# Attention in passes of two heads on row tiles of TensorE, with the value products ahead of each unit

## The chip, the cores and the metric

The kernel is one program that runs on all 8 cores of a Trainium2 chip. Each pair of cores computes one of four sequences, and each core of the pair stores its half of the tokens. The metric is the device time of the slowest core, in microseconds. The profile pages show that slowest core, here core 5.

## The reference, cut to what matters

The model has four layers of blocks on `[4, 1024, 128]` activations. The other blocks (a wave attention, scans, convolutions, mixtures of experts, a gated linear attention) are left alone. The softmax attention that the change rewrites is computed four times: once in `_L0_ffn_ref`, which is called for two layers, once in `_L2_attn_b_ref`, and once, with a causal mask, in `_L3_attn_a_ref`.

```python
qkv = h @ w_qkv + b_qkv
q, k, v = ...                      # 16 heads of 8
scores = jnp.einsum('bqhd,bkhd->bhqk', q, k) / np.sqrt(DK)
attn = jax.nn.softmax(scores, axis=-1)
o = jnp.einsum('bhqk,bkhd->bqhd', attn, v).reshape(B, S, D)
x = x + o @ w_o + b_o
```

A core has one sequence of 1,024 tokens, so each head has 1,024 x 1,024 scores. In the causal one, keys after the query are masked.

## The kernel before, in words

`attention_inputs` makes q and k, splits each number into three bf16 parts and stores them by heads to DRAM (`scratch`). `attention_stacks` loads them back as stacks: a head's 48 rows of parts of q, and of k, in a half of the 128 partitions, 64 rows for each half, so that one product of bf16 stacks gives scores of nearly float32 precision. Rows 32 to 37 (`MAXROW` to `BEYOND`) are kept free: in the q stack they take minus the maximum of each query's scores in three bf16 parts, in the k stack they hold ones, and so the score product subtracts the maximum by itself. The q stack holds two heads in its two halves (r = 0 and 1), and there are two such pairs in a group of four heads. The k stack has two copies, one for each r, in which the other head's rows are zero, so every score product contracts all 128 rows with one head in them.

`attention` runs over 8 steps (`it`): 4 groups of four heads, and in each group two halves of 512 queries. A step has 8 tiles of 128 keys (`kt`; 4 in the first half when causal) and two pairs, which are its 16 units. For each unit:

- TensorE (`scores`, L1396): two products 128 x 512 into one of two buffers `s_ps`; keys lie on the partitions.
- ScalarE (L1520): one exponential 128 x 1024 of both, into one of four slots of `prob`.
- TensorE (`values`, L1412): once for both pairs, four products of 9 columns (8 of v and a one for the sum) in float32, each to its own 32 partitions of `o_ps`.

The maxima are computed ahead of that with products of their own, queries on the partitions (`maximum`, L1360): 64 of them for a group, each 128 x 512 into a ring of three banks, and VectorE reduces each (L1541). When the 32 of a step are done, VectorE takes their negative (L1560), GpSimd splits it into three parts (L1309 to L1315; VectorE when causal), TensorE turns them to rows (`turn`, L1380, into a buffer of `s_ps`) and ScalarE copies the rows into the q stack (`rows`, L1487). The scores of the step wait for that. The first 32 maxima of an attention go through seven banks, split between ScalarE (L1505) and VectorE (L1537), before any score. A step's output is finished while the next one runs, by a tail of three: `sums` (L1422) with a reciprocal, `spread` (L1431) with a multiplication, `project` (L1438) with an addition; each takes a bank of the ring.

Nothing is scheduled by a planner: each engine runs its instructions in the order of this code. The order on TensorE before is:

```python
for n, (kt, pair) in enumerate(units(half)):
    now = range(issued(it, n), issued(it, n + 1))
    ...
    scores(it, n)
    for m in now[ahead:]:
        maximum(m, m + tails(it, n))
    if pair == 1 and kt % VALUES == 0:
        ...
                values(it, kt - back)
```

so the value products of a tile of keys stand behind the scores and maxima of the next tile. `bank_free` makes a maximum wait until VectorE has read the bank of three uses before.

## Time and profile before

| | us |
|---|---|
| median of 3 runs | 2457.53 |
| lowest and highest of them | 2456.61 to 2461.72 |
| the profiled execution, device time | 2462.39 |
| its span on the slowest core (core 5) | 2460.7 |
| spans of the eight cores | 2432.1 to 2460.7 |
| busy in the span: TensorE, VectorE, ScalarE, GpSimd | 2005.2, 1650.2, 1198.0, 372.7 |
| first matmul of the four attentions | 241.7, 698.8, 1670.2, 2011.2 |

The span is from the first to the last instruction. "PE" is TensorE's matmuls, "PEld" its weight loads, "DVE" VectorE, "ACT" ScalarE, "POOL" GpSimd, "SP" the engine that issues DMAs. A busy time counts overlapping matmuls once; matmuls are pipelined, so a busy PE is not one at its peak. "PEclk" is the TensorE clock granted, as a share of 2.4 GHz: 1.00 is 2.4 GHz and 0.50 is 1.2 GHz.

### The profile page before, as it was taken

The numbers are of one execution on the slowest core, as the hardware profiler recorded it, in microseconds if no ns is written. First come the engines' busy times: TensorE is split into PE (matmuls) and PEld (weight loads), VectorE is DVE, ScalarE is ACT, GpSimd is POOL, SyncE is SP. The second block draws the span as 40 slices with busy tenths as digits, with TensorE's granted clock in tenths as the row PEclk, the third lists the DMA queues.
The fourth block names the chain that finished last, engine by engine and source line by source line (L and its number), as shares of the span: only waits on it lengthen the run. The fifth ranks groups of instructions, "written<-read, shape, count | busy, mean of one in ns | idle before, by whom it ended". The sixth has DMA issues, their size and how long they took to land. (4 is left out here: it accounts for less than half of the span.)

```text
span 2460.7 us, 29215 instructions; the slowest of 8 cores (2432.1 to 2460.7 us)
## 1 busy us (share of the span) xinstructions
PE 2005.2 (81%) x10285; PEld 1016.6 (41%) x10285; DVE 1650.2 (67%) x2424; ACT 1198.0 (49%) x1620; POOL 372.7 (15%) x450
## 2 busy tenths in 40 slices
PE   2677999888879998986768787867999768989767
PEld 2453233366423325734325363542332534347335
DVE  5763988377478855947976475567884748738466
ACT  2884666654246675443224341435666425455304
POOL 2000031100000000005533030020000301114203
PEclk7787999899789998987789898998999989889878
DMA  1002400010020001112212020041000240004242
GB/s 27 1 1 65 125 14 14 1 56 14 1 78 14 14 1 40 31 32 86 103 43 70 1 71 28 3 108 38 14 14 1 70 132 14 14 1 138 42 106 74
DMA packets 104885, 104.54 MB, mean 42 GB/s; under 512 B 52884, under 2 KB 73364, under 8 KB 104228
## 3 DMA queue, kind: packets, MB, share of 16 engines
q1 hardware_dynamic: 104740, 102.68, 15.0%
q8 instruction: 82, 1.34, 0.2%
q14 instruction: 63, 0.52, 0.1%
HBM read 88.17 MB, written 14.02 MB: 42 GB/s over the span
## 5 line engine op out<-in xcount | busy, mean ns | idle before, releaser
L1520 ACT ACTIVATE a_prob<-a_s_ps 128x1024 f32<-128x1024 f32 x480 | 453.7, 980 | 242.7 <-PE a_s_ps L1396 238.9
L1541 DVE TENSOR_REDUCE a_halves<-a_ring 128x1 f32<-128x512 f32 (+3 forms) x848 | 518.8, 659 | 77.0 <-PE a_ring L1360 62.2
L1360 PE MATMUL a_ring<-stacks_k,stacks_q 128*128 128x512 bf16 (+3 forms) x901 | 309.3, 380 | 24.4 <-DVE a_running L1537 13.9
L1396 PE MATMUL a_s_ps<-stacks_q,stacks_k 128*128 128x512 bf16 x960 | 274.0, 370 | 11.1 <-ACT a_prob L1520 10.6
L649 ACT ACTIVATE m_held_high<-m_held 128x512 fp32r<-128x512 f32 (+1 forms) x251 | 157.7, 631 | 188.9 <-PE m_out_ps L563 75.1
L1412 PE MATMUL a_o_ps<-a_prob,v 128*9 128x512 f32 (+1 forms) x1920 | 239.5, 580 | 2.0 <-ACT a_prob L1520 1.1
L1360 PEld LDWEIGHTS a_ring<-stacks_k,stacks_q 128*128 128x128 bf16 x901 | 88.8, 99 | 258.1 <-DVE a_halves L1541 139.1
L814 DVE TENSOR_TENSOR m_held<-m_held,m_wide 128x512 f32<-128x512 f32 x144 | 139.2, 995 | 36.3 <-DMA m_wide<-m_in_dram 36.3
L518 POOL TENSOR_TENSOR m_held_low<-m_held,m_held_high 128x512 fp32r<-128x512 f32 (+1 forms) x83 | 124.3, 1505 | 204.9 <-ACT m_held_high L649 204.7
L1396 PEld LDWEIGHTS a_s_ps<-stacks_q,stacks_k 128*128 128x128 bf16 x960 | 85.3, 100 | 127.5 <-ACT a_prob L1520 41.3
L561 PE MATMUL m_out_ps<-m_held_high,L_wd_high 128*128 128x512 f32 x240 | 102.8, 428 | 42.1 <-DVE m_held_low L518 29.3
L2027 PE MATMUL s_ps<-s_hc,s_ident 128*128 128x512 f32 x128 | 83.1, 792 | 51.2 <-DVE s_hc L2079 51.0
L561 PE MATMUL m_gate_ps<-m_h_high,L_wa_high 128*128 128x512 f32 x240 | 100.7, 419 | 0.0
L562 PE MATMUL m_gate_ps<-m_h_low,L_wa_high 128*128 128x512 f32 x240 | 99.0, 413 | 0.0
L563 PE MATMUL m_gate_ps<-m_h_high,L_wa_low 128*128 128x512 f32 x240 | 98.3, 410 | 0.0
L562 PE MATMUL m_out_ps<-m_held_low,L_wd_high 128*128 128x512 f32 x240 | 98.0, 408 | 0.0
L563 PE MATMUL m_out_ps<-m_held_high,L_wd_low 128*128 128x512 f32 x240 | 97.7, 407 | 0.0
L166 POOL MEMSET n_eps<- 128x1 f32 x21 | 1.7, 99 | 572.8 <-POOLq L31 493.2
L219 ACT ACT_TABLE_LOAD x19 | 24.4, 1283 | 128.9 <-PEq L31 128.9
L2047 ACT ACTIVATE s_decay<-dl,s_a_col 128x1024 f32<-128x1024 f32 x32 | 36.6, 1148 | 100.2 <-DVE s_hs L2068 100.2
L519 DVE SCALAR_TENSOR_TENSOR m_held_low<-m_held,m_held_high 128x512 fp32r<-128x512 f32 x128 | 85.3, 687 | 0.0
L2756 PE MATMUL w_turn_ps<-w_ident,w_weight 128*128 128x128 f32 (+3 forms) x336 | 58.1, 327 | 30.0 <-DVE w_weight L3035 29.8
(590 smaller groups left out, 3663.9 us busy)
## 6 DMA issues: line engine op xcount, KB each, us to landing
m_wide<-m_in_dram SPq DMA_DIRECT2D x160, 128.0 KB, 3.0
m_wide<-m_in_dram SPq DMA_DIRECT2D x64, 256.0 KB, 3.4
s_cb<-scan_rows SPq DMA_DIRECT2D x11, 1024.0 KB, 5.4
heads<-i_part SPq DMA_DIRECT2D x12, 384.0 KB, 3.3
heads<-i_part SPq DMA_DIRECT2D x36, 128.0 KB, 3.1
l_vs<-l_v_rows SPq DMA_DIRECT2D x16, 256.0 KB
l_gs<-l_g_rows SPq DMA_DIRECT2D x16, 256.0 KB, 7.9
stacks_q<-heads SPq DMA_DIRECT2D x26, 128.0 KB, 2.7
```

Of the source, the lines that this page charges most:

```text
L518: return engine.tensor_tensor(held_low[0:part, u % HELD, :], whole, high, ALU.subtract)
L519: return engine.scalar_tensor_tensor(out=held_low[0:part, u % HELD, :], in0=whole, scalar=0.0, in1=high, op0=ALU.max, op1=ALU.subtract)
L561: nc.tensor.matmul(to, high, x_high, start=start, stop=False)
L562: nc.tensor.matmul(to, high, x_low, start=False, stop=False)
L563: return nc.tensor.matmul(to, low, x_high, start=False, stop=stop)
L649: nc.scalar.activation(held_high[0:part, u % (EARLY + 1), :], held[0:part, u % HELD, :], ACT.Copy if glu else ACT.Relu).then_inc(s.high, 1)
L814: V.tensor_tensor(held[:, u % HELD, :], held[:, u % HELD, :], wide_rows[:, k % WIDE, :], ALU.mult).then_inc(s.hid, 1)
L1360: mm = nc.tensor.matmul(bank(use + i)[:, 0:keys], qs[:, g, pair, q * 128:(q + 1) * 128], ks[:, g, r, pair, kh * TB:kh * TB + keys], start= ...
L1396: mm = nc.tensor.matmul(s_ps[:, use % 2, r, off:TB], ks[:, g, r, pair, kt * 128:(kt + 1) * 128], qs[:, g, pair, half * TB + off:(half + 1) ...
L1412: mm = nc.tensor.matmul(o_ps[32 * j:32 * j + DH + 1, off:TB], v_all[:, 4 * G + j, kt, :], prob[:, (first_step(it) + kt) % 4, 2 * pair + r, ...
L1520: nc.scalar.activation(prob[:, step % 4, 2 * pair:2 * pair + 2, off:TB], s_ps[:, use % 2, :, off:TB], ACT.Exp, scale=SCALE).then_inc(s.s_r ...
L1541: V.reduce_max(halves[:, q // 4, 2 * (j % 2 * 4 + q % 4) + j // 2, kh:kh + 1], ring[:, use % 3, 0:keys], AX.X).then_inc(s.ring_read, 1)
```

## The change

It rewrites `attention`, and the stacks that feed it:

- The k stack has one copy. Head r = 0 lies on rows 0 to 63 and head r = 1 on rows 64 to 127, in both stacks, and every score or maximum product contracts 64 rows of one head. The products of r = 0 and of r = 1 are on different row tiles of TensorE. The rows for the maxima are 3 for each head, at 32 and at 96.
- A step becomes two passes (`h`), one for each pair of heads; a pass has one unit for each tile of keys (8; 4 in the first half when causal). Each pass has its own 16 maxima (8 when causal, first half), its own nmax, split, turn and rows, which are 16 chains instead of 8.
- The maxima run one pass ahead instead of one step and 10 more (24 when causal). The first 16 go in pairs through `s_ps`, and VectorE alone reduces two banks at a time (`first_maxima`); 4 more follow before the first turn. ScalarE's copies and the scans are gone.
- In a unit TensorE does a maximum of r = 1, a score of r = 0, a maximum of r = 0, a score of r = 1. `prob` has 12 slots of one unit.
- Value products (four heads at once, as before) need both passes of a step: the first half of the tiles is multiplied in the second pass of the step, in every other unit, the second half in the next step's first pass. In the last step they follow at a distance of one unit. They stand ahead of the unit's maxima and scores.
- The tail of a step stands behind units 2, 4 and 6 of the second pass of the next step. GpSimd's causal mask is done for each unit of two heads.

```diff
-    k = ctx.enter_context(nc.sbuf_tensor(f"{name}_k", [128, SLOTS_OF_STACK, 2, 2, SEQ], BF16))
+    k = ctx.enter_context(nc.sbuf_tensor(f"{name}_k", [128, SLOTS_OF_STACK, 2, SEQ], BF16))
...
-                to = k[64 * r:64 * r + 64, slot, r] if z else q[64 * r:64 * r + 64, slot]
+                to = (k if z else q)[64 * r:64 * r + 64, slot]
...
+    def empty(sp, slots, done):
+        count = slots.stop - slots.start
+        for r in range(2):
+            at = 64 * r + MAXROW
+            sp.dma_start(q[at:at + PARTS, slots].rearrange("p g e (c t) -> p (g e c) t", t=TB),
+                         zero[0:PARTS].unsqueeze(1).to_broadcast([PARTS, 2 * count * SEQ // TB, TB])).then_inc(done, 16)
...
+    WARM, FILL, SLOTS_OF_PROB = 2, 4, 12
+    STEPS = 2 * GROUPS
+    PASSES = 2 * STEPS
...
+    def maxima(half, pair):
+        todo = []
+        for kh in range(2):
+            for q in reversed(range(4 * half, 4 * half + 4)):
+                keys = min(TB, (q + 1) * 128 - kh * TB) if causal else TB
+                todo += [(half, pair, r, q, kh, keys) for r in (1, 0) if keys > 0]
+        return todo
+    group_maxima = [m for half in range(2) for pair in range(2) for m in maxima(half, pair)]
+    NM, M0 = len(group_maxima), len(maxima(0, 0))
+    late_from = min(k for k, (_, _, _, q, kh, _) in enumerate(group_maxima) if kh or q >= 4)
...
+    START = M0 + 4
+    def issued(h, n):
+        lo, hi, at, share = START, maxima_through(1) + 2, n, turn_at(0)
+        if h or n > turn_at(0):
+            before = h if n > turn_at(h) else h - 1
+            lo, hi = (maxima_through(min(i, PASSES - 1)) + 2 for i in (before + 1, before + 2))
+            share = units(before) - turn_at(before) + (turn_at(before + 1) if before + 1 < PASSES else 2)
+            at = n - turn_at(before) if before == h else n + units(before) - turn_at(before)
+        done = lo + (hi - lo) * at // share
+        return min(done - done % 2, ALL)
...
+    values_at = collections.defaultdict(list)
+    for it in range(STEPS):
+        count = steps(it % 2)
+        if it == STEPS - 1:
+            for kt in range(count - 1):
+                values_at[2 * it + 1, kt + 1].append((it, kt))
+            continue
+        for kt in range(count // 2):
+            values_at[2 * it + 1, 2 * kt + 1].append((it, kt))
+        apart = min(2, units(2 * it + 2) // (count // 2))
+        for kt in range(count // 2, count):
+            values_at[2 * it + 2, apart * (kt - count // 2)].append((it, kt))
+    tails_at = collections.defaultdict(list)
+    for it in range(STEPS - 1):
+        h = 2 * it + 3
+        at = [(h, 2), (h, 4), (h, 6)] if units(h) == 8 else [(h, 1), (h, 3), (h + 1, 1)]
+        for where, kind in zip(at, ("sums", "spread", "project")):
+            tails_at[where].append((kind, it))
...
+                rows = slice(64 * r, 64 * r + 64)
                 diagonal = causal and kh == q // 4
-                for i in range(beside):
-                    r, pair = divmod(group_maxima[k + i][0], 2)
-                    mm = nc.tensor.matmul(bank(use + i)[:, 0:keys], qs[:, g, pair, q * 128:(q + 1) * 128],
-                                          ks[:, g, r, pair, kh * TB:kh * TB + keys], start=True, stop=not diagonal,
-                                          skip_group_check=True)
-                    if not diagonal:
+                mm = nc.tensor.matmul(bank_of(m)[:, 0:keys], qs[rows, g, pair, q * 128:(q + 1) * 128],
+                                      ks[rows, g, pair, kh * TB:kh * TB + keys], start=True, stop=not diagonal,
+                                      skip_group_check=True)
+                if not diagonal:
+                    if m >= M0:
                         mm.then_inc(s.ring, 1)
-                if diagonal:
-                    for i in range(beside):
-                        nc.tensor.matmul(bank(use + i)[:, keys - 128:keys], ident_bf[:], mask_q[:],
-                                         start=False, stop=True, skip_group_check=True).then_inc(s.ring, 1)
+                    elif m % 2:
+                        mm.then_inc(s.early, 1)
...
+                for q in range(4):
+                    for r in range(2):
+                        rows = slice(64 * r + MAXROW, 64 * r + MAXROW + PARTS)
+                        mm = nc.tensor.matmul(s_ps[rows, use % 2, 0, q * 128:(q + 1) * 128],
+                                              nparts[:, h % 2, 2 * q + 1 - r, :], ident_bf[:],
                                               start=True, stop=True, skip_group_check=True)
                 mm.then_inc(s.sc, 1)
...
+                mm = nc.tensor.matmul(s_ps[:, use % 2, r, off:TB], ks[rows, g, pair, n * 128:(n + 1) * 128],
+                                      qs[rows, g, pair, half * TB + off:(half + 1) * TB],
+                                      start=True, stop=True, skip_group_check=True)
+                if r == 1:
+                    mm.then_inc(s.sc, 1)
...
+            for m in range(0, START, 2):
+                maximum(m)
+                maximum(m + 1)
+                mask_pair(m)
+                keep_warm(2)
+            turn(0)
             keep_warm(FILL)
-            for it in range(STEPS):
-                half = it % 2
-                for n, (kt, pair) in enumerate(units(half)):
-                    now = range(issued(it, n), issued(it, n + 1))
-                    ahead = 1 if not causal and (pair == 0 or n == len(units(half)) - 1) else 0
-                    for m in now[:ahead]:
-                        maximum(m, m + tails(it, n))
-                    scores(it, n)
-                    for m in now[ahead:]:
-                        maximum(m, m + tails(it, n))
-                    if pair == 1 and kt % VALUES == 0:
-                        for back in range(VALUES, 0, -1):
-                            if kt:
-                                values(it, kt - back)
-                            elif it:
-                                values(it - 1, steps(1 - half) - back)
...
+            for h in range(PASSES):
+                for n in range(units(h)):
+                    now = range(issued(h, n), issued(h, n + 1), 2)
+                    for it, kt in values_at[h, n]:
+                        values(it, kt)
+                    for m in now[0:1]:
+                        maximum(m)
+                    scores(h, n, 0)
+                    for m in now[0:1]:
+                        maximum(m + 1)
+                    scores(h, n, 1)
+                    for m in now[0:1]:
+                        mask_pair(m)
+                    for m in now[1:]:
+                        maximum(m)
+                        maximum(m + 1)
+                        mask_pair(m)
+                    for kind, it in tails_at[h, n]:
+                        if kind == "sums":
+                            sums(it)
+                        elif kind == "spread":
+                            spread(it)
                         else:
-            for back in range(VALUES, 0, -1):
-                values(STEPS - 1, steps(1) - back)
+                            project(it)
+                    if n == turn_at(h) and h + 1 < PASSES:
+                        turn(h + 1)
+            values(STEPS - 1, steps(1) - 1)
```

What it moves on TensorE, at the two places that matter below. First, in the first attention, the boundary between two steps. L1360 and L1396 (now L1380 and L1427) are maxima and scores, L1412 (L1444) value products, L1380 with `a_nparts` (L1411) a turn. Before:

```order
L1412 MATMUL a_o_ps<-a_prob,v 9x512 x4
L1360 MATMUL a_ring<-stacks_k,stacks_q 128x512
L1396 MATMUL a_s_ps<-stacks_q,stacks_k 128x512 x2
L1360 MATMUL a_ring<-stacks_k,stacks_q 128x512
L1380 MATMUL a_s_ps<-a_ident_bf,a_nparts 6x128 x8
L1396 MATMUL a_s_ps<-stacks_q,stacks_k 128x512 x2
L1360 MATMUL a_ring<-stacks_k,stacks_q 128x512 x2
L1412 MATMUL a_o_ps<-a_prob,v 9x512 x4
```

Now, at the boundary between the first and the second pass of a step:

```order
L1411 MATMUL a_s_ps<-a_ident_bf,a_nparts 3x128 x8
L1380 MATMUL a_ring<-stacks_k,stacks_q 128x512
L1427 MATMUL a_s_ps<-stacks_q,stacks_k 128x512
L1380 MATMUL a_ring<-stacks_k,stacks_q 128x512
L1427 MATMUL a_s_ps<-stacks_q,stacks_k 128x512
L1380 MATMUL a_ring<-stacks_k,stacks_q 128x512
L1427 MATMUL a_s_ps<-stacks_q,stacks_k 128x512
L1380 MATMUL a_ring<-stacks_k,stacks_q 128x512
L1427 MATMUL a_s_ps<-stacks_q,stacks_k 128x512
L1444 MATMUL a_o_ps<-a_prob,v 9x512 x4
L1380 MATMUL a_ring<-stacks_k,stacks_q 128x512
```

Two units of maxima and scores, one of each pass, now stand between the turn and the value products; these are the first of the step (`kt` 0), they wait for the exponential of the unit just ahead of them, and the next maximum is behind them.

Second, the end of the first attention, where no maxima are left. Before:

```order
L1396 MATMUL a_s_ps<-stacks_q,stacks_k 128x512 x2
L1412 MATMUL a_o_ps<-a_prob,v 9x512 x4
L1396 MATMUL a_s_ps<-stacks_q,stacks_k 128x512 x4
L1412 MATMUL a_o_ps<-a_prob,v 9x512 x4
L1396 MATMUL a_s_ps<-stacks_q,stacks_k 128x512 x4
L1412 MATMUL a_o_ps<-a_prob,v 9x512 x8
```

Now:

```order
L1444 MATMUL a_o_ps<-a_prob,v 9x512 x4
L1427 MATMUL a_s_ps<-stacks_q,stacks_k 128x512 x2
L1473 MATMUL a_ring<-a_on,first_f_wo 128x512
L1444 MATMUL a_o_ps<-a_prob,v 9x512 x4
L1427 MATMUL a_s_ps<-stacks_q,stacks_k 128x512 x2
L1444 MATMUL a_o_ps<-a_prob,v 9x512 x4
```

A unit's value products now stand ahead of the next unit's scores, where two units' scores stood between them.

## Rows read from the trace of the kernel before

**Rows 1.** Cores, the slowest: its span and mean granted clock.
```profile
core 5: 2460.7 us, clock 0.897
```

**Rows 2.** Windows, first attention: stretch, length, busy PE, PEld, DVE, ACT, POOL, PEclk, DMA, GB/s.
```profile
300.00:360.00 60.00, 59.28 (x354) 20.30 (x354) 51.86 (x85) 40.54 (x42) 16.87 (x19) 1.00 0.05 14
```

**Rows 3.** Timeline, one tile of keys: start, duration of the merged row, engine, line.
```profile
343.71 1.04 PE L1412 MATMUL a_o_ps<-a_prob,v 128*9 128x512 f32 x8
344.68 0.39 PE L1360 MATMUL a_ring<-stacks_k,stacks_q 128*128 128x512 bf16 x1
344.91 0.59 PE L1396 MATMUL a_s_ps<-stacks_q,stacks_k 128*128 128x512 bf16 x2
345.11 2.58 DVE L1541 TENSOR_REDUCE a_halves<-a_ring 128x1 f32<-128x512 f32 x4 [0.28 <-PE a_ring L1360]
...
345.54 1.94 ACT L1520 ACTIVATE a_prob<-a_s_ps 128x1024 f32<-128x1024 f32 x2 [0.87 <-PE a_s_ps L1396]
...
346.51 1.04 PE L1412 MATMUL a_o_ps<-a_prob,v 128*9 128x512 f32 x8
```

**Rows 4.** Timeline, from one step's copied rows to the next one's.
```profile
339.90 1.01 ACT L1487 ACTIVATE stacks_q<-a_s_ps 6x1024 bf16<-6x1024 f32 x1
...
361.86 0.18 DVE L1560 TENSOR_REDUCE a_nmax<-a_halves 128x16 f32<-128x32 f32 x1
...
362.98 0.23 POOL L1315 TENSOR_TENSOR a_nparts<-a_nrest,a_nparts 128x16 bf16<-128x16 f32 x1
...
364.70 0.61 PE L1380 MATMUL a_s_ps<-a_ident_bf,a_nparts 128*6 128x128 bf16 x8
365.64 1.01 ACT L1487 ACTIVATE stacks_q<-a_s_ps 6x1024 bf16<-6x1024 f32 x1
```

**Rows 5.** Timeline, VectorE, fifteen maxima back to back.
```profile
2020.60 9.05 DVE L1541 TENSOR_REDUCE a_halves<-a_ring 128x1 f32<-128x512 f32 x15
```

**Rows 6.** Timeline, TensorE, two parts of a tail and what follows each.
```profile
351.18 0.95 PE L1422 MATMUL a_ring<-a_sum_rows,a_o_sb 128*128 128x4 f32 x8
...
351.99 0.59 PE L1396 MATMUL a_s_ps<-stacks_q,stacks_k 128*128 128x512 bf16 x2
...
360.94 1.02 PE L1438 MATMUL a_ring<-a_on,first_f_wo 128*128 128x512 f32 x2
...
361.80 0.59 PE L1396 MATMUL a_s_ps<-stacks_q,stacks_k 128*128 128x512 bf16 x2
```

**Rows 7.** Timeline, first attention: first and last exponentials, last value products.
```profile
271.16 3.77 ACT L1520 ACTIVATE a_prob<-a_s_ps 128x1024 f32<-128x1024 f32 x4 [3.40 <-PE a_s_ps L1396]
...
460.61 3.88 ACT L1520 ACTIVATE a_prob<-a_s_ps 128x1024 f32<-128x1024 f32 x4 [0.49 <-PE a_s_ps L1396]
...
464.55 1.05 PE L1412 MATMUL a_o_ps<-a_prob,v 128*9 128x512 f32 x8 [0.36 <-ACT a_prob L1520]
```

**Rows 8.** Windows of TensorE: L193 (64-row products) and L1006 (128-row products), busy PE.
```profile
219.30:220.80 1.50, 1.31 (x16) 1.00 0.00 0
...
225.70:227.00 1.30, 1.05 (x8) 1.00 0.61 213
```

**Rows 9.** Timeline, TensorE, causal attention: same place in two steps.
```profile
2053.41 1.90 PE L1412 MATMUL a_o_ps<-a_prob,v 128*9 128x512 f32 x16
...
2090.50 0.39 PE L1360 MATMUL a_ring<-stacks_k,stacks_q 128*128 128x512 bf16 x1 [0.21 <-DVE a_halves L1541]
...
2091.18 1.03 PE L1422 MATMUL a_ring<-a_sum_rows,a_o_sb 128*128 128x4 f32 x8 [0.30 <-DVE a_halves L1541]
...
2093.29 3.27 PE L1412 MATMUL a_o_ps<-a_prob,v 128*9 128x512 f32 x16
```

**Rows 10.** Windows of TensorE, around the second place of rows 9.
```profile
2093.00:2096.00 3.00, 3.00 (x17) 0.50 0.02 5
```

**Rows 11.** Timeline, causal attention: first exponential, and a wait.
```profile
2034.60 2.00 ACT L1520 ACTIVATE a_prob<-a_s_ps 128x1024 f32<-128x1024 f32 x2 [11.06 <-PE a_s_ps L1396]
...
2117.08 0.61 PE L1360 MATMUL a_ring<-stacks_k,stacks_q 128*128 128x512 bf16 x1 [2.60 <-DMA stacks_k<-heads]
```

475 lines of the change are left out of this document (225 added, 250 removed).

## The prediction

> **What bounds the kernel now.** I read the cores first: the slowest has a span of 2460.7 us [rows 1], and the profiled execution took 2462.4, which is 4.9 above the median of the runs. The sum below is made on 2462.4; at its end 4.9 are taken off.
>
> Then the windows of the first attention: TensorE is busy 59.28 of 60 us at the full clock, VectorE 51.86 and ScalarE 40.54 [rows 2]. The timeline of one tile of keys says why: from one group of value products to the next are 346.51 − 343.71 = 2.80 us, in which VectorE works 2.58 and ScalarE 1.94 [rows 3]. TensorE's share is 8 products (4 maxima, 4 scores) at about 0.20 (0.59 for two, 0.39 for one) and 0.97 of values until the next product starts: 8 x 0.21 + 0.97 = 2.65, and 0.15 of switching and drain. TensorE is the bound, and VectorE follows 9% behind.
>
> Third, a step: from one step's copied rows to the next one's are 365.64 − 339.90 = 25.74 us [rows 4], for 8 x 2.80 = 22.4 and a tail and a turn. The chain from the last maximum to the rows (nmax 361.86, split, turn 364.70, rows 365.64) is hidden, since the maxima run ten ahead of it. So three non-causal attentions are 8 steps each of about 25.7, with a start (first matmul at 241.7, first exponential at 271.16) and an end (last values at 464.55, which wait for ScalarE) [rows 7].
>
> **The change part by part.** Latencies that I lay the new order out with: product to reduction 0.43 and second score to exponential 0.41 [rows 3]; VectorE 9.05/15 = 0.60 for one maximum [rows 5], and about 0.74 from its start until a product may use the bank (2.58/4 = 0.65 [rows 3] and a latency taken at 0.1); exponential about 1.0 (3.88/4) and 0.06 to its values [rows 7]; nmax to the end of its split 1.35, turn to rows 0.94 [rows 4]; sums 0.81 and project 0.86 on TensorE until the next product starts [rows 6], spread between nothing and these, taken at 0.5.
>
> *Row tiles.* Products of r = 0 and r = 1 contract 64 rows each and can run together. The rows nearest to this are products of 64 rows at another line: 1.31/16 = 0.082 against 1.05/8 = 0.131 for 128 rows [rows 8], a factor of 1.6 where 2 would be perfect. A step has 64 maxima and scores. At a factor of 2 they take 32 x 0.21 = 6.7, at 1.6 8.4. With values 8 x 0.97, tail 0.81 + 0.5 + 0.86 = 2.2, two turns of 0.6 [rows 4] and some drains, TensorE needs 18.8 to 20.5 us of a step, where it needed 25.7. VectorE worked 51.86 x 25.74/60 = 22.2 a step [rows 2, 4], of which 32 x 0.65 = 20.6 are maxima and 1.6 the rest; at 0.60 a maximum and with 0.5 more for the doubled chain it needs 32 x 0.60 + 2.1 = 21.3, ScalarE 16 x 1.0 + two row copies + the copy of the output = 18.5. If nothing but work counted, VectorE would bound a step at 21.3.
>
> *Values in front.* Here work is not all. A pass's first units need the rows of its own chain, and the value products of `kt` 0 stand in front of unit 1 of the second pass, right behind unit 0. They wait for the exponential of unit 0, which stands on ScalarE behind the last exponentials of the pass before, the row copy and the copy of the output. Behind the waiting values stand the maxima, so VectorE gets nothing either. I laid out a step, t = 0 at the values of `kt` 0: unit 1 until 1.4; unit 2's second pair of maxima at 2.1, since three banks make it wait for VectorE; sums until 3.5; values of `kt` 1 at 3.6; of 2 at 6.9 behind the spread; of 3 at 11.2 behind project and turn; in the next step's first pass of 4 to 7 at 12.7, 15.1, 17.6 and 20.0; last unit's products until 21.4; turn at 21.5; exponential of unit 6 until 22.6; rows until 23.7 (6 x 1024 took 1.01; now two copies, 1.0 to 2.0, taken at 1.15); exponential of unit 7 until 24.7; output copy until 25.3 (half an exponential's columns, so 0.55); exponential of unit 0 until 26.3; and the next step's values of `kt` 0. **An interval of 26.3**, against 25.7; TensorE stands from 24.2 to 26.3.
>
> *Start.* The first 16 maxima go as 8 wide reductions. Alone they would be 16 x 0.60 = 9.6, two at a time saves fixed cost, taken 9.1: from 243.5 to 252.6. Split 1.35, turn and rows 2.2, score and latency 0.6: first exponential at 256.8, 14.4 earlier [rows 7]. The first pass (no values, VectorE's 9.6 and a chain) puts the first values at 268.9. Then one interval without a tail of 23.3, five of 26.3, one of 26.1: values of the last pass's first tile at 449.8.
>
> *Last pass.* Values at a distance of one, in front of the next unit: product chain 0.97 + 0.41 + exponential 1.02 + 0.05 = 2.45 for each unit, 7 times 17.2: last values at 467.0, where they were at 464.55. Before, ScalarE bound this end at 3.88 for 4 units' worth [rows 7].
>
> So each non-causal attention is +2.4, three +7. The pairing at 1.6 instead of 2 lengthens the stretches in which TensorE sets the pace; 8.4 − 6.7 = 1.7 us of each step, a fifth of it taken as uncovered (none to all: 0 to +36): 0.35 x 21 intervals = +7.
>
> *Clock.* The same line of 16 value products took 1.90 at one place and 3.27 at another, where the clock granted was 0.50 [rows 9, 10], that is 1.2 GHz; ahead of it TensorE had waited for VectorE, 0.21 and 0.30 us among others. The change adds a wait of about 2 us in every interval. Each fall costs about 1.4; between none and one at each of 21 boundaries I take half: +15. The last pass, with TensorE waiting in every unit, could lose 0.72 x (0.97 + 0.41) x 7 = 7 more in each attention; no row decides it.
> The Trainium skill, TensorE: Matmul & The Clock Gate, section A second HAM failure mode: psum-queue depth-cycling, tells of an engine that idles briefly between groups of products while it cycles through banks, and whose clock swings between its two levels. That speaks against this change, which keeps a ring of three banks. By that rule the clock would swing in every attention, which is the second rival's time below; by rows 9 and 10 the cost is that of single falls.
>
> *Drains.* Values to scores and back left 0.15 in a tile of keys [rows 3]; the change adds some ten changes between 64 and 128 rows (turns, sums, spread, project) a step. They are in the layout at 0.05 to 0.09, mostly beside VectorE's work: nothing more in the sum, up to +0.5 x 21 = +10 for the range.
> The Trainium skill, TensorEngine Tiling (Array Packing), section Key Properties, says that changing the tiling mode drains TensorE; by that the +10 would stand in the sum, which gives 2492.
>
> *Causal attention.* Its first matmul is at 2011.2 and its first exponential at 2034.60 [rows 11]; 8 maxima instead of 40 ahead give about 2021: −14. The wait of 2.60 for the late stacks [rows 11] and a slow clock behind it, 1.4, go: −4. Four groups at +1.5 by the same stalls: +6. The last pass, with few maxima: +7. Sum −5, between −20 and +10.
>
> *Other engines.* SP issues twice as many `empty` DMAs in a load; they are small and the stacks were loaded before the first maximum, so nothing, up to +2 for an attention if the first stack comes later. GpSimd splits 16 chains of half the size: 0.23 for one piece of 16 columns [rows 4], and it is busy 16.87 of 60 [rows 2]; a chain still takes 1.35. GpSimd's masks for each unit are covered likewise.
>
> Sum: 7 + 7 + 15 − 5 = +24: 2486 on the profiled execution, 2481 on the median. I forecast 2480, its own range 2455 to 2520. A measurement of this kernel can tell about 5 us, 0.2%, from no change.
>
> **Rivals.**
> 1. *VectorE sets the pace: faster.* If ScalarE is ahead at the boundary (row copy nearer 1.0, output copy at another place), the stall shrinks and an interval goes towards VectorE's 21.3. For it: TensorE has 5 us less to do and the other two fit. Against it: maxima stand behind the waiting values, and VectorE cannot work ahead with three banks. My effective interval is 26.3 + 0.35 + 0.7 (clock) = 27.35; the break-even is at 27.35 − 24/21 = 26.2, so 25.1 laid out. At an effective 24.5 the time is 2481 − 21 x 2.85 = 2421, at the bound of 21.3 about 2355. Chance 0.27.
> 2. *The clock stays low*, in most of the attention. TensorE's 18.8 grow by the 1.72 of rows 9 to 32.3, which is 6 past the interval: 2466 (without the +15) + 126 = 2592. Chance 0.06. Against it: one fall in the rows returned.
> 3. *The row tiles don't run together*, so the change doesn't do what it says. 32 x 0.21 = 6.7 more, less the 2 that TensorE stands: +4.7 x 21 = +99, 2580. Against it: rows 8, where 64 rows were 1.6 times as fast. Chance 0.05.
> 4. *The parts cancel*: stalls as laid out, no falls, no loss in pairing; 2459. Chance 0.05.
>
> **How the numbers follow.** The forecast has 0.57. Of that 0.01 is faster, 0.03 within 0.2%, 0.53 slower. Faster: 0.27 + 0.01 = 0.28. The same: 0.05 + 0.03 = 0.08. Slower: 0.53 + 0.06 + 0.05 = 0.64. The range takes the forecast's own, the milder two thirds of rival 1 down to 2410, and up to 2535 for the clock in the last pass and the drains; left out are 0.08 of rival 1 and 0.11 of rivals 2 and 3.
>
> **What the changed profile would show.** First exponential at about 257; L1380's and L1427's products of a pair start about 0.2 apart and together; 26 to 27 us from one step's second turn to the next; L1444 at unit 1 of each second pass waits about 2 us for ScalarE; the last pass takes 2.45 us a unit, and ends near 467; the granted clock in the attentions is under 1.00 in some slices around the boundaries; TensorE is busy less than before, VectorE about as much. It is wrong if the interval is under 26, if VectorE is busy over nine tenths of the window 300 to 360, if the clock stays at 1.00 throughout or at 0.50 for long, or if the last pass goes at ScalarE's pace.

## The result, and the profile after

The change takes 2555.9 us (median of 4 runs, 2555.1 to 2606.6), the kernel before 2459.6 in the same session (4 runs, 2456.6 to 2465.5). The ratio is 1.039 with a 95% interval of 1.0363 to 1.0416: 96 us slower. Forecast were 2480 and a range up to 2535, so the sign is right and the size is missed by 76 us. In some runs the cores of one die show a lower granted clock and the time is some per cent longer (2606.6 is one); all further medians leave such runs out, by which the change has 2555.5, and so do the ratios.

The slowest core is now core 6. Below, the line of the cores [rows 1], then from the page the span, the busy times, the granted clock in 40 slices, and the groups of maxima, exponentials, values and scores.

```profile
core 6: 2554.1 us, clock 0.849
```

```profile
span 2554.1 us, 29991 instructions; the slowest of 8 cores (2542.1 to 2554.1 us)
...
PE 1967.7 (77%) x10467; PEld 943.6 (37%) x10503; DVE 1652.7 (65%) x2460; ACT 1201.0 (47%) x1604; POOL 391.2 (15%) x578
...
PEclk6687889799788988997889899988987977869988
...
L1572 DVE TENSOR_REDUCE a_halves<-a_ring 128x1 f32<-128x512 f32 (+3 forms) x904 | 542.2, 657 | 160.3 <-PE a_ring L1380 120.6
L1548 ACT ACTIVATE a_prob<-a_s_ps 128x1024 f32<-128x1024 f32 x480 | 459.3, 981 | 325.8 <-PE a_s_ps L1427 324.1
L1380 PE MATMUL a_ring<-stacks_k,stacks_q 64*128 64x512 bf16 (+3 forms) x904 | 306.9, 412 | 58.0 <-DVE a_halves L1572 55.6
L1444 PE MATMUL a_o_ps<-a_prob,v 128*9 128x512 f32 (+1 forms) x1920 | 293.4, 676 | 66.3 <-ACT a_prob L1548 62.4
L1427 PE MATMUL a_s_ps<-stacks_q,stacks_k 64*128 64x512 bf16 x960 | 302.4, 420 | 28.5 <-ACT stacks_q L1522 18.9
```

TensorE is busy less (1967.7 us, 2005.2 before), VectorE as much (1652.7, 1650.2), and the span is 93.4 longer: the time went into waiting and into a lower clock. The values (L1444) now wait 62.4 us for ScalarE, the maxima 55.6 for VectorE, and VectorE 120.6 for maxima. Mean granted clock on the slowest core: 0.849, where it was 0.897.

The window that had TensorE full and at 1.00 [rows 2], and the boundary between the two passes of a step in it:

```profile
300.00:360.00 60.00, 48.58 (x352) 12.51 (x346) 47.61 (x81) 40.22 (x46) 21.87 (x32) 0.94 0.05 14
```

```profile
341.68 0.39 PE L1411 MATMUL a_s_ps<-a_ident_bf,a_nparts 128*3 128x128 bf16 x8
...
342.81 1.19 ACT L1522 ACTIVATE stacks_q<-a_s_ps 3x512 bf16<-3x512 f32 x2
...
344.14 0.40 PE L1427 MATMUL a_s_ps<-stacks_q,stacks_k 64*128 64x512 bf16 x2 [0.69 <-ACT stacks_q L1522]
...
344.94 0.59 ACT L1530 ACTIVATE a_o_sb<-a_o_ps 128x512 f32<-128x512 f32 x1
345.42 1.03 ACT L1548 ACTIVATE a_prob<-a_s_ps 128x1024 f32<-128x1024 f32 x1
...
346.50 1.90 PE L1444 MATMUL a_o_ps<-a_prob,v 128*9 128x512 f32 x8 [1.77 <-ACT a_prob L1548]
...
348.33 0.60 PE L1380 MATMUL a_ring<-stacks_k,stacks_q 64*128 64x512 bf16 x1
...
348.97 2.49 DVE L1572 TENSOR_REDUCE a_halves<-a_ring 128x1 f32<-128x512 f32 x4 [3.51 <-PE a_ring L1380]
```

What to see: the last two units of the first pass are through TensorE, the row copies take ScalarE until 344.0, two exponentials and the output copy follow, and the values of `kt` 0 get theirs at 346.50. TensorE stood 1.77 us, and after it the same eight products take 1.90 and not 1.05: the clock fell from 2.4 to 1.2 GHz in the wait. VectorE got no maximum for 3.51 us, since the next one stands behind these values.

The three stretches of each attention, from the timelines of the slowest cores (first maximum to first values; to the first values of the last step; to the last values), in us, each rounded by itself:

| | first non-causal | second | third | causal |
|---|---|---|---|---|
| before | 31.7 + 174.8 + 15.5 = 222.0 | 31.6 + 174.8 + 15.5 = 221.8 | 32.5 + 174.8 + 15.5 = 222.8 | 29.1 + 129.9 + 13.2 = 172.3 |
| after | 27.0 + 193.4 + 22.4 = 242.8 | 27.3 + 191.4 + 23.3 = 242.0 | 27.2 + 193.5 + 22.4 = 243.1 | 21.3 + 165.3 + 25.3 = 211.9 |

So the non-causal attentions lose 20.2 to 20.8 each and the causal one 39.6, together 101; some 8 come back between them. The start got 4 to 8 shorter, the steps 17 to 35 longer, and the last step 7 to 12.

The last pass of the second attention, values only: start, busy, wait.

```profile
936.32 1.90 PE L1444 MATMUL a_o_ps<-a_prob,v 128*9 128x512 f32 x8 [1.12 <-ACT a_prob L1548]
...
940.49 1.90 PE L1444 MATMUL a_o_ps<-a_prob,v 128*9 128x512 f32 x8
...
944.04 1.90 PE L1444 MATMUL a_o_ps<-a_prob,v 128*9 128x512 f32 x8 [1.12 <-ACT a_prob L1548]
...
951.15 1.05 PE L1444 MATMUL a_o_ps<-a_prob,v 128*9 128x512 f32 x8 [1.12 <-ACT a_prob L1548]
...
953.63 1.04 PE L1444 MATMUL a_o_ps<-a_prob,v 128*9 128x512 f32 x8
...
956.20 1.05 PE L1444 MATMUL a_o_ps<-a_prob,v 128*9 128x512 f32 x8 [1.20 <-ACT a_prob L1548]
```

From 936.32 to 944.04 there are two units and the tail's sums, at 1.90 a group of values; from 951.15 on, at 1.05, a unit takes 953.63 − 951.15 = 2.48 and 2.57 us. At the low clock a unit without a tail took 3.55 (944.04 to 947.59). The layout had 2.45 for all.

The causal attention as one window, before and after (length, busy PE, PEld, DVE, ACT, POOL, granted clock), and the group of its values, before and after:

```profile
2012.04:2184.30 172.26, 153.02 (x1087) 65.98 (x1086) 123.89 (x271) 90.79 (x127) 25.84 (x39) 0.95 0.06 16
```

```profile
2069.33:2281.20 211.87, 176.37 (x1130) 53.71 (x1131) 133.76 (x307) 97.91 (x135) 32.12 (x71) 0.75 0.05 13
```

```profile
L1412 PE MATMUL a_o_ps<-a_prob,v 128*9 128x512 f32 (+3 forms) x384 | 38.6, 521 | 0.9 <-POOL a_prob L1300 0.9
```

```profile
L1444 PE MATMUL a_o_ps<-a_prob,v 128*9 128x512 f32 (+3 forms) x384 | 57.7, 661 | 10.4 <-ACT a_prob L1548 7.0 <-POOL a_prob L1303 3.2
```

TensorE is busy 23.4 us more and idle 16.2 more (35.5, was 19.3). A clock of 0.75 is half of the time at 1.2 GHz; before, with 0.95, it was a tenth. The values are the clean gauge of it, as they are the same products before and after (384 records of the profile): 57.7 us busy instead of 38.6.

### The profile page after: what moved, and what is told of

The parts are those of the page before. It is cut to its first block and busy times, and to the rows that moved or that the text cites. A ratio compares the mean times of both kernels' runs of the same rounds, so it can differ in the third digit from the quotient of the medians.

```text
span 2554.1 us, 29991 instructions; the slowest of 8 cores (2542.1 to 2554.1 us)
## 1 busy us (share of the span) xinstructions
PE 1967.7 (77%) x10467; PEld 943.6 (37%) x10503; DVE 1652.7 (65%) x2460; ACT 1201.0 (47%) x1604; POOL 391.2 (15%) x578
## 5 line engine op out<-in xcount | busy, mean ns | idle before, releaser
L1572 DVE TENSOR_REDUCE a_halves<-a_ring 128x1 f32<-128x512 f32 (+3 forms) x904 | 542.2, 657 | 160.3 <-PE a_ring L1380 120.6
L1548 ACT ACTIVATE a_prob<-a_s_ps 128x1024 f32<-128x1024 f32 x480 | 459.3, 981 | 325.8 <-PE a_s_ps L1427 324.1
L1380 PE MATMUL a_ring<-stacks_k,stacks_q 64*128 64x512 bf16 (+3 forms) x904 | 306.9, 412 | 58.0 <-DVE a_halves L1572 55.6
L1444 PE MATMUL a_o_ps<-a_prob,v 128*9 128x512 f32 (+1 forms) x1920 | 293.4, 676 | 66.3 <-ACT a_prob L1548 62.4
L1427 PE MATMUL a_s_ps<-stacks_q,stacks_k 64*128 64x512 bf16 x960 | 302.4, 420 | 28.5 <-ACT stacks_q L1522 18.9
L1380 PEld LDWEIGHTS a_ring<-stacks_k,stacks_q 64*128 64x128 bf16 x904 | 72.9, 97 | 393.2 <-DVE a_halves L1572 273.3
L814 DVE TENSOR_TENSOR m_held<-m_held,m_wide 128x512 f32<-128x512 f32 x144 | 145.7, 1040 | 30.9 <-DMA m_wide<-m_in_dram 30.6
L561 PE MATMUL m_out_ps<-m_held_high,L_wd_high 128*128 128x512 f32 x240 | 103.0, 429 | 38.4 <-DVE m_held_low L518 28.3
L1522 ACT ACTIVATE stacks_q<-a_s_ps 3x512 bf16<-3x512 f32 x128 | 75.3, 588 | 70.8 <-PE a_s_ps L1411 69.3
L1427 PEld LDWEIGHTS a_s_ps<-stacks_q,stacks_k 64*128 64x128 bf16 x960 | 69.5, 97 | 93.5 <-issue 40.6
```

The lines of the kernel that those rows point to most:

```text
L561: nc.tensor.matmul(to, high, x_high, start=start, stop=False)
L814: V.tensor_tensor(held[:, u % HELD, :], held[:, u % HELD, :], wide_rows[:, k % WIDE, :], ALU.mult).then_inc(s.hid, 1)
L1380: mm = nc.tensor.matmul(bank_of(m)[:, 0:keys], qs[rows, g, pair, q * 128:(q + 1) * 128], ks[rows, g, pair, kh * TB:kh * TB + keys], start= ...
L1427: mm = nc.tensor.matmul(s_ps[:, use % 2, r, off:TB], ks[rows, g, pair, n * 128:(n + 1) * 128], qs[rows, g, pair, half * TB + off:(half + 1 ...
L1444: mm = nc.tensor.matmul(o_ps[32 * j:32 * j + DH + 1, off:TB], v_all[:, 4 * G + j, kt, :], prob[:, slot_of[2 * it + pair, kt], r, off:TB], ...
L1548: nc.scalar.activation(prob[:, slot_of[h, n], :, off:TB], s_ps[:, use % 2, :, off:TB], ACT.Exp, scale=SCALE).then_inc(s.s_read, 1)
```

## The experiments

Two theories at the start. Q, the queue order: what costs is that maxima and scores stand behind values that wait. C, the clock: the waits are short, but each brings TensorE down to 1.2 GHz. All ratios are to the kernel before, on the same chip; the change itself is at 1.039. An interval is the time from the first values of a step to those of the next; its inner five are the second to sixth of the seven of a non-causal attention, which makes 120 over the eight cores. "A fall" is a stretch in which the granted clock goes from 2.4 to 1.2 GHz; in the change the short ones last 3 to 4 us, the long ones 9 to 10. Attention times are of the slowest core of one profiled execution, unless said otherwise.

**e1_behind.** The value products behind their unit's scores and maxima, everywhere.

```diff
-                    for it, kt in values_at[h, n]:
-                        values(it, kt)
                     for m in now[0:1]:
                         maximum(m)
...
+                    for it, kt in values_at[h, n]:
+                        values(it, kt)
                     for kind, it in tails_at[h, n]:
```

> The value products stand behind their unit's maxima and scores; nothing else differs from the change (2555.9 us). Theory Q (queue order: what costs is that maxima and scores stand behind value products that wait): at each step boundary two more maxima reach VectorE during the wait, 1.2 us x 21 = 25; the last pass goes at about 1.5 us a unit instead of 3.2, 7 x 1.7 x 3 = 36; the causal attention gives about 20 back: about 2475. Theory C (clock: the price is in falls of the granted clock, which any wait at a boundary brings): a wait is still there, so the clock still falls and the time stays above 2535.

Measured: 2439.8 us, ratio 0.988 (0.979 to 0.997), 116 faster than the change. A boundary of the second attention, and a window of 60 us there:

```profile
786.08 0.40 PE L1427 MATMUL a_s_ps<-stacks_q,stacks_k 64*128 64x512 bf16 x2 [0.62 <-ACT stacks_q L1522]
...
786.89 0.59 ACT L1530 ACTIVATE a_o_sb<-a_o_ps 128x512 f32<-128x512 f32 x1
...
787.36 1.95 ACT L1548 ACTIVATE a_prob<-a_s_ps 128x1024 f32<-128x1024 f32 x2
...
788.45 1.05 PE L1444 MATMUL a_o_ps<-a_prob,v 128*9 128x512 f32 x8 [0.80 <-ACT a_prob L1548]
...
789.42 0.39 PE L1380 MATMUL a_ring<-stacks_k,stacks_q 64*128 64x512 bf16 x1
...
789.85 1.29 DVE L1572 TENSOR_REDUCE a_halves<-a_ring 128x1 f32<-128x512 f32 x2 [1.10 <-PE a_ring L1380]
```

```profile
760.00:820.00 60.00, 51.92 (x400) 14.74 (x392) 53.89 (x94) 46.91 (x53) 5.87 (x23) 1.00 0.05 15
```

The values still wait, but 0.80 us and with a unit's maxima issued ahead of them: VectorE misses 1.10 instead of 3.51, the clock stays at 1.00 in this window, and VectorE is busy 53.9 of 60. An interval is 23.8 us instead of 27.6, in 109 of the inner 120; the others have a fall and take 24.7 to 27.8. The last passes of the non-causal attentions took 11.7 us in the three of 24 in which the clock held, and up to 17.2 in the others. Q held and undershot its size, since the clock came back with the order. The second attention takes 213.7 (242.0), the causal one 191.7 (211.9).

**e2_late.** Values in front, but later.

```diff
-            for kt in range(count - 1):
-                values_at[2 * it + 1, kt + 1].append((it, kt))
+            for kt in range(count - 2):
+                values_at[2 * it + 1, kt + 2].append((it, kt))
...
-            values_at[2 * it + 1, 2 * kt + 1].append((it, kt))
+            values_at[2 * it + 1, min(2 * kt + 2, count - 1)].append((it, kt))
...
+            values(STEPS - 1, steps(1) - 2)
             values(STEPS - 1, steps(1) - 1)
```

> Values stay in front of their unit, but in the second pass of a step they stand one unit later (units 2, 4, 6 and 7 instead of 1, 3, 5 and 7), and in the last step at a distance of two units instead of one. Theory Q: the wait for the first exponential of the second pass is gone or down to a few tenths, about 2 us x 21 = 42, and the last passes give 36, the causal one 20: 2455 to 2475. Theory C: above 2535, unless the waits go and the clock with them, in which case the granted clock in the window 300 to 360 rises from 0.94 to 1.00.

Measured: 2473.6, ratio 1.004 (1.000 to 1.008). Intervals of 24.5 where the clock holds, 26 to 28 where it falls; last passes of 15 to 16 instead of 22 to 23. The distance alone gives back 82 us of 116.

**e3_warm.** The order of the change, with the wait at the boundary filled.

```diff
-                mm = nc.tensor.matmul(s_ps[:, use % 2, r, off:TB], ks[rows, g, pair, n * 128:(n + 1) * 128],
-                                      qs[rows, g, pair, half * TB + off:(half + 1) * TB],
-                                      start=True, stop=True, skip_group_check=True)
+                for _ in range(4 if (r == 1 and n == 0 and pair and h > 1) else 1):
+                    mm = nc.tensor.matmul(s_ps[:, use % 2, r, off:TB], ks[rows, g, pair, n * 128:(n + 1) * 128],
+                                          qs[rows, g, pair, half * TB + off:(half + 1) * TB],
+                                          start=True, stop=True, skip_group_check=True)
...
+                if kt == 0 and it:
+                    pe.wait_ge(s.o_copied, it)
+                    keep_warm(4)
                 pe.wait_ge(s.s_read, score_use(2 * it + 1, kt) + 1)
...
-                if kt == 0 and it:
-                    pe.wait_ge(s.o_copied, it)
```

> The order is that of the change, but TensorE is given products without use where it waits at a step boundary: the first score of the second pass is issued four times, and four products of zeros stand between the copy of the output and the values of kt 0. Theory C: the clock stays up at the boundary, and the 0.86 us of the value products and about 1 us of the unit behind them come back: 1.8 x 21 + 10 for the causal attention = about 48, 2508. Theory Q: the waits are as long as before, and the clock is worth less than 15: 2541 to 2560.

Measured: 2535.5, ratio 1.027 (1.019 to 1.034), 20 faster. The same boundary of the second attention and its window:

```profile
786.14 0.59 ACT L1532 ACTIVATE a_o_sb<-a_o_ps 128x512 f32<-128x512 f32 x1
786.62 1.03 ACT L1550 ACTIVATE a_prob<-a_s_ps 128x1024 f32<-128x1024 f32 x1
...
787.01 0.81 PE L1355 MATMUL a_o_ps<-stacks_zero 128*128 128x512 bf16 x3 [0.63 <-ACT a_o_sb L1532]
...
787.75 1.05 PE L1446 MATMUL a_o_ps<-a_prob,v 128*9 128x512 f32 x8
...
788.74 0.39 PE L1380 MATMUL a_ring<-stacks_k,stacks_q 64*128 64x512 bf16 x1
...
789.16 2.48 DVE L1574 TENSOR_REDUCE a_halves<-a_ring 128x1 f32<-128x512 f32 x4 [2.50 <-PE a_ring L1380]
```

```profile
760.00:820.00 60.00, 49.76 (x369) 14.36 (x372) 46.88 (x81) 40.55 (x47) 5.04 (x19) 1.00 0.05 14
```

The values take 1.05, the clock is 1.00 in the window and fell at two of the boundaries between steps instead of all. An interval is 26.6 us: the layout of the prediction had 26.3 without a fall. So of the 27.5 to 29.5 in the change a short fall is 1.0 and a long one 2.9, and the other 2.8 down to the 23.8 of e1_behind are queue order. The last pass took 17.5 us in the three of 24 in which the clock held, and up to 21.7 in the others. In the causal attention the fillers cost 6.5 (218.4; 2.5 in the mean of the eight cores, 214.8 for 212.3) and its clock was 0.78. C alone is not the cause.

**e4_samerow.** Neighbours of the same row tile.

```diff
-                    scores(h, n, 0)
+                    scores(h, n, 1)
                     for m in now[0:1]:
                         maximum(m + 1)
-                    scores(h, n, 1)
+                    scores(h, n, 0)
```

(the wait and the signal of a unit move with its first and last score)

> In each unit the order is maximum r = 1, score r = 1, maximum r = 0, score r = 0 instead of alternating rows, so that only the middle two can run together: three product times of about 0.21 us instead of two. If TensorE's time sets the pace within a step, 16 units x 0.21 x 32 passes/2 in four attentions = about +75, 2630. If waits for VectorE and ScalarE set it (theory Q, and the layout of the prediction), a fifth of that or less: up to 2571.

Measured: 2605.8, ratio 1.058 (1.048 to 1.069), 50 slower than the change, between the two expectations. First, what the edit did on TensorE:

```profile
386.76 0.39 PE L1380 MATMUL a_ring<-stacks_k,stacks_q 64*128 64x512 bf16 x2
386.99 0.38 PE L1427 MATMUL a_s_ps<-stacks_q,stacks_k 64*128 64x512 bf16 x2
```

In eight of the sixteen units of a step the two maxima start together and then the two scores, though they are not neighbours in the order of the code, and nothing is lost. In most of the others the four start one by one (387.20, 387.42, 387.93 and 388.16), with a wait in between, and 0.22 is lost where the change starts two at once.

Second, the intervals. One with a short and one with a long fall, of this run and then of the change:

```profile
380.92:409.21 28.29, 24.38 (x158) 6.22 (x159) 21.83 (x37) 19.02 (x21) 2.22 (x9) 0.92 0.00 1
812.85:843.61 30.76, 27.15 (x159) 7.51 (x159) 21.99 (x37) 19.12 (x21) 2.21 (x9) 0.83 0.01 1
```

```profile
850.95:878.39 27.44, 22.31 (x159) 5.74 (x159) 21.78 (x37) 18.70 (x21) 2.22 (x9) 0.94 0.00 1
793.99:823.53 29.54, 24.98 (x159) 6.63 (x159) 21.85 (x37) 18.70 (x21) 2.22 (x9) 0.84 0.01 1
```

In the second attention an interval is 30.8 instead of 27.5, which looks like 16 units x 0.21 = 3.4. It is not: with the same kind of fall it is 28.3 for 27.4 to 27.7, and 30.5 to 30.8 for 29.5, so the product times cost 0.7 to 1.3. The rest is the clock. Falls of 10 us or more are in 97 of the 120 inner intervals, where the change has 28 long ones. Why they last longer is open.

**e5_mask, e6_behind_mask.** The causal masks ahead of the second score; in e6 with the values behind.

```diff
-                    scores(h, n, 1)
                     for m in now[0:1]:
                         mask_pair(m)
+                    scores(h, n, 1)
```

> The order of the change, but in the causal attention the two mask products of a pair of maxima stand ahead of the unit's second score, not behind it (60 pairs have masks). VectorE waited 37.3 us for these products there, 14.2 before the change. If that wait is part of what the causal attention lost (it takes 211.9 us from first maximum to last values, 172.3 before), each pair comes 0.2 to 0.4 earlier: about -12, 2544. If the causal attention lost by its clock and its boundaries: within 4 of the change.

> Values behind the unit (e1_behind) and the masks ahead of the second score. By e1_behind 2443; masks count: 2431; masks don't count: 2443 within 4.

Measured: e5 2567.8, ratio 1.043 (1.036 to 1.050), causal attention 225.5; e6 2443.4, ratio 0.993 (0.989 to 0.996), 193.0. Worse by 13.6 and by 1.3, in the mean of the eight cores by 12 and by 5. VectorE does not get its bank sooner: it waits 42.6 us for masks in e5, where it waited 37.3. A product of 128 rows now stands between the two of 64 that could have run together, and the clock of the attention went from 0.75 to 0.71; which of the two did it is not shown. The idea failed.

**e7_last.** Values behind their unit in the last pass alone.

```diff
+                    last = h == PASSES - 1
-                    for it, kt in values_at[h, n]:
+                    for it, kt in values_at[h, n] if not last else ():
                         values(it, kt)
```

(and the same loop behind the unit, for the last pass)

> Values stand behind their unit in the last pass of each attention alone, in front of it elsewhere. In e1_behind the last pass took 17 us instead of 22 to 23 (25 causal). Theory Q: 6 x 3 + 8 = 26 come back: 2530, and the rest of what e1_behind gained is the step boundaries. If the last pass is slow by its clock alone: above 2545.

Measured: 2518.1, ratio 1.024 (1.015 to 1.032), 37 faster. Last passes of 13.2 to 13.6 instead of 22.4 to 23.3, causal 16.9 instead of 25.3: 28 + 8 = 36. In e1_behind the last passes gave 26, since its clock was lower there; the other 85 of its gain in the attentions lie between the first values and the last step, at the boundaries and inside the steps.

**e8_zeros.** The causal attention with more for TensorE to do.

```diff
+                if causal and kt < steps(half) - 1:
+                    for _ in range(2):
+                        nc.tensor.matmul(o_ps[:], zero_bf[:, 0:128], zero_bf[:], start=False, stop=False,
+                                         skip_group_check=True)
                 mm.then_inc(s.pv, 1)
```

> The order of the change; in the causal attention two products of zeros, added to the output, stand behind each group of value products but a step's last, 56 groups. If its granted clock (0.75) is what costs there, it rises over 0.9 and the attention gets shorter in spite of 112 more products: 211.9 to about 195, 2540. If not, they add 56 x 0.43 = 24 or a part of it: 2560 to 2580.

```profile
2064.93:2287.16 222.23, 182.83 (x1195) 55.34 (x1211) 134.51 (x307) 97.76 (x135) 32.34 (x71) 0.82 0.05 13
```

Measured: 2566.3, ratio 1.043 (1.034 to 1.052). The clock in the causal attention rose to 0.82, not over 0.9, and it got 10 longer. 112 products at 0.21 are 24, so something came back, but less than they cost.

**e9_mask64, e10_behind_mask64.** Masks of 64 rows. The ground for it in the trace of the change, a unit of the causal attention at the full clock:

```profile
2099.32 0.39 PE L1380 MATMUL a_ring<-stacks_k,stacks_q 64*128 64x512 bf16 x1 [0.21 <-DVE a_halves L1572]
2099.32 0.39 PE L1427 MATMUL a_s_ps<-stacks_q,stacks_k 64*128 64x512 bf16 x1
...
2099.64 0.28 PE L1395 MATMUL a_ring<-a_mask_q,a_ident_bf 128*128 128x128 bf16 x2
...
2099.86 0.41 PE L1444 MATMUL a_o_ps<-a_prob,v 128*9 128x128 f32 x8
```

The mask starts 0.32 after the pair, whose 512 columns need 0.21.

```diff
-                for i in range(2):
-                    mm = nc.tensor.matmul(bank_of(m + i)[:, keys - 128:keys], ident_bf[:], mask_q[:],
-                                          start=False, stop=True, skip_group_check=True)
...
+                for part in range(2):
+                    for i in range(2):
+                        rows = slice(64 - 64 * i, 128 - 64 * i)
+                        mm = nc.tensor.matmul(bank_of(m + i)[:, keys - 128:keys],
+                                              (other_ident if part else ident_bf)[rows],
+                                              (other_mask if part else mask_q)[rows],
+                                              start=False, stop=bool(part), skip_group_check=True)
...
```

(`other_ident` and `other_mask` are the same constants with their halves of 64 rows exchanged)

> The order of the change; in the causal attention each mask is added by two products of 64 rows in the row tile of its own maximum instead of one of 128 rows (60 pairs; four short products for two). In the trace of the change a product of 64 rows starts 0.21 after a mask product of 128 columns, where before the change one of 128 rows started 0.05 after it, and a mask starts 0.32 after the pair of 512 columns, 0.10 more than its columns. Theory D (changes between 64 and 128 rows cost on TensorE): 60 x (0.16 + 0.10) = 16, less some that VectorE covers: the causal attention takes 198 to 204 us instead of 211.9, the kernel about 2546. If the causal attention lost by its clock and boundaries alone: 211 to 216.

> Values behind their unit, and masks of 64 rows. By e1_behind 2443 with 191.7 for the causal attention; by theory D 180 to 184 for it and about 2433.

The causal attention of e9 (slowest core) and of e10 (core 0):

```profile
2064.45:2274.24 209.79, 171.46 (x1258) 62.40 (x1259) 133.32 (x307) 97.77 (x135) 32.03 (x71) 0.73 0.04 12
```

```profile
1941.19:2125.15 183.96, 160.76 (x1259) 59.49 (x1259) 132.85 (x307) 98.72 (x135) 33.04 (x71) 0.79 0.05 14
```

Measured: e9 2555.6, ratio 1.043 (1.041 to 1.046), causal 209.8; in the mean of the eight cores 210.8 for the change's 212.3. So in the order of the change the masks are worth next to nothing. e10 2433.4, ratio 0.993 (0.990 to 0.995). Its slowest core has 193.2, but that core is the exception: the other seven have 182.3 to 187.1, and six of them at most 184.2, where the cores of e1_behind have 186.0 to 194.4 (means 185.4 and 191.3). That is what theory D said for this order, 180 to 184. The changes of rows cost about 6 us of the attention once the values stand behind, and are hidden behind other waits in the order of the change. It is one profiled execution of each, and the whole kernels, in different sessions, are too close to tell apart (0.993 and 0.988).

**e11_all.** As e10, with the values of the second pass one unit later.

```diff
-            values_at[2 * it + 1, 2 * kt + 1].append((it, kt))
+            values_at[2 * it + 1, min(2 * kt + 2, count - 1)].append((it, kt))
```

> As e10_behind_mask64, and the values of a step's second pass one unit later (units 2, 4, 6, 7). If the wait of 0.8 for the first exponential that is left at a boundary of e1_behind (interval 23.8) is worth its time and brings the clock down, an interval goes to 23 and the kernel to about 2413; if VectorE or the other waits hold it: within 5 of e10_behind_mask64.

Measured: 2444.7, ratio 0.997 (0.994 to 1.000). Intervals of 24.3, with some of 26 to 27 where the clock falls, against 23.8 in e1_behind; causal attention 189.0 in the mean of the cores, for 185.4 in e10. The wait for the exponential was worth nothing once the values stood behind; later values did not help.

**e12_pieces.** VectorE's weight pieces at the end of a pass.

```diff
-                    if h > 1 and n % 3 == 2:
+                    if h > 1 and n == units(h) - 1:
```

> The order of the change; VectorE splits the next block's weights (six pieces of 1.9 us and three short ones in the causal attention) behind the last unit of a pass instead of after every third unit, where VectorE waits for maxima anyway. If the pieces, which hold the three banks, are part of what the causal attention lost: 211.9 to about 203, 2547. If not: within 4 of the change. They are there before the change too, where the maxima ran further ahead.

Measured: 2564.1, ratio 1.046 (1.037 to 1.054), causal attention 211.5 against 211.9, and 211.3 to 215.3 on cores 0 to 3. No part of it.

**e13_dup, e14_behind_dup, e15_behind_dup1.** Every score of the causal attention twice (e13 in the order of the change, e14 in that of e1_behind), or the second of each unit twice (e15).

```diff
-                mm = nc.tensor.matmul(s_ps[:, use % 2, r, off:TB], ks[rows, g, pair, n * 128:(n + 1) * 128],
+                for _ in range(2 if causal else 1):
+                    mm = nc.tensor.matmul(s_ps[:, use % 2, r, off:TB], ks[rows, g, pair, n * 128:(n + 1) * 128],
```

> The order of the change; in the causal attention every score product is issued twice, 192 products without use, which gives TensorE about the load of the kernel before. Theory K (the causal attention lost by its clock, which falls once a pass since pairs of 64 rows leave TensorE idle while it waits for VectorE and for the boundaries): the clock rises from 0.75 to over 0.9, and the attention takes less than 211.9 in spite of the products, about 200: 2545. If its queue order and chains lost the time: 192 x 0.1 to 0.2 more, 230 to 250, and the clock little changed.

> e1_behind (values behind their unit) with every score product of the causal attention issued twice. Theory K: clock over 0.9 and about 180 instead of 191.7. Otherwise 205 to 225.

> e1_behind with the second score of each unit of the causal attention issued twice, 96 products without use. Theory K: between e1_behind (191.7) and e14_behind_dup, clock above 0.78. Otherwise 198 to 210.

The windows of the causal attention of e1_behind, e14_behind_dup and e13_dup:

```profile
1978.21:2169.87 191.66, 170.11 (x1131) 54.88 (x1131) 134.15 (x307) 98.97 (x135) 32.26 (x71) 0.78 0.05 15
```

```profile
1971.38:2167.45 196.07, 179.41 (x1324) 61.32 (x1323) 134.79 (x307) 99.33 (x135) 32.30 (x71) 0.83 0.05 14
```

```profile
2065.40:2286.45 221.05, 194.18 (x1323) 63.29 (x1323) 134.15 (x307) 98.81 (x135) 32.39 (x71) 0.77 0.05 13
```

Measured: 2571.2, 2434.8 and 2445.3 us, with 2451.2 and 2457.4 for the kernel before (no ratio). The causal attentions take 221.0, 196.1 and 199.3. On the slowest cores the clock rose by 0.02 to 0.05 and the attentions got 4 to 9 longer; in the means of the eight cores by 0.04 to 0.07, and 2 to 8 longer. 192 products cost next to nothing behind the values (4.4 us), so part of TensorE's time there was free; but this load does not hold the clock, and theory K in its simple form fell.

## Why the prediction was right and wrong

The direction was right. The step that failed is the term of the causal attention, put at −5 and measured at +39.6; with it, the last passes were laid out at 17.2 us and took 22.4 to 23.3. In both the clock was left out as a cost. The parts, in order:

- **The start** was right to 1 us: 28.0 to 28.3 us from first matmul to first values (27.0 to 27.3 from the first maximum), worked out as 268.9 − 241.7 = 27.2.
- **The interval** was laid out as 26.3 and is 26.6 where the clock holds (e3_warm, 64 of its 120). The wait of about 2 us at the values of `kt` 0 is there with 1.77 and VectorE's pause behind it with 3.51. With the terms for clock and pairing the stretch to the last step was to be 188.4 and is 191.4 to 193.5: short by 3 to 5 in each attention.
- **The clock term** is where those are. I took half of the boundaries at 1.4. It fell at every one, for 1.0 us or for 2.9, in the mean of the inner intervals for 1.4 (28.0 against 26.6), so the price of a fall was right and their number was not. The values of the second non-causal attention, the same 512 products, are busy 78.3 us instead of 66.9:

```profile
L1444 PE MATMUL a_o_ps<-a_prob,v 128*9 128x512 f32 x512 | 78.3, 678 | 18.6 <-ACT a_prob L1548 18.5
```

- **The last pass** failed in size: 17.2 forecast, 22.4 to 23.3 measured. The chain was right (2.48 a unit at the full clock, 2.45 worked out), but most of it ran at 1.2 GHz with 3.55 a unit. Where the clock held, the pass took 17.5 (e3_warm), as laid out. I had named this loss, up to 7, and kept it out of the sum because no row decided it; a pass with a wait in every unit was the place to take it in.
- **The causal attention** is the step that broke the forecast: −5, measured +39.6, which is 45 of the 72 us between the sum's +24 and the +96 measured. The gain at the start was −12.3 to the first exponential (−14 taken), but only −7.9 at the first values; the last step lost 12.1 (7 taken), and the seven intervals between lost 35.4, for which the sum had +6 for four groups and −4. Its only clock term was a gain, the 1.4 of a fall that goes, though rows 9 and 10 showed this attention to be the one with falls already. Its passes are short (4 units in the first halves), so it has as many chains and boundaries as a non-causal one for three quarters of the units (96 for 128). By the windows above, 23.4 of the 39.6 are longer busy time and 16.2 idle time. Values behind the unit bring back 20.2 (8.4 of them in the last pass, by e7_last). Against the kernel before 19.4 are left, of which 17.1 are TensorE's busy time (170.1 for 153.0) at a clock of 0.78. Masks of 64 rows take about 6 of them (e10_behind_mask64). That the rest is the clock is a reading of busy times; mask order, weight pieces and more load did not bring it back. What brings the clock down in each of those passes, and how it could be held, stays open.
- **What bounds a step** was right in the main. I argued that TensorE, with 18.8 to 20.5 us of work in 26.3, no longer binds, and took a fifth of a loss in pairing as uncovered, 0.35. In e4_samerow at most eight units lose 0.22 each, 1.8 a step, and at the same kind of fall 0.7 to 1.3 of it shows: more than a fifth, but far from the 3.3 that the interval grew by. What TensorE's order does cost is in the waits, and in how long the falls are.
- **The rivals.** Rival 3 is out: the tiles run together. Rival 2, a clock low in most of the attention, is wrong for the non-causal attentions (0.88) and half true of the causal one (0.75). Rival 1, VectorE at the pace, did not come in the order of the change; in that of e1_behind, at 23.8 an interval and with VectorE at nine tenths, it nearly does, and the kernel beats the one before by 1.2% (0.3 to 2.1). So the rewrite could pay all along, and the place of the values took it. What part of that the row tiles have, apart from the passes and the new maxima, no run tells.

On the clock, the Trainium skill, TensorE: Matmul & The Clock Gate, section A second HAM failure mode: psum-queue depth-cycling, tells of a clock that swings between its two levels where TensorE idles between groups. This case's trace agrees: one fall at each boundary, values at 1.90 instead of 1.05 behind it. The loss is about 1.0 for the short falls, 92 of 120, and 2.9 for the long ones, in the mean the 1.4 that I had taken from rows 9 and 10, but at every boundary instead of half of them, and in the last passes besides. Weighed as a mechanism with a chance of 0.06, it deserved more.

On the change of rows, the Trainium skill, TensorEngine Tiling (Array Packing), section Key Properties, says that a change of the tiling mode drains TensorE. The trace agrees: a mask starts 0.32 after 64-row products of 512 columns, and started 0.22 after one of 128 rows in the kernel before. Taking some 120 such masks away is worth 1.5 to 2 us in the order of the change (e9_mask64) and about 6 with the values behind (e10_behind_mask64), not the 16 that the rows added up to. The +10 of the prediction was for the turns and tails of the non-causal steps, which no run tests; the interval of 26.6 against the 26.3 laid out leaves 0.3 us a step for it.
